# Fourteen dense node tiles moved from the cosine stage to the heads stage, and the dense tiles of three stages run as a longer pipeline

### What is the reference?

```python
edge_index = jnp.stack([src, dst])
x = _layernorm(x + _L0_gnn_ref(x, edge_index, ...), axis=-1)   # two mean convolutions with a leaky ReLU between, unit length
x = _layernorm(x + _L1_gnn_ref(x, edge_index, ...), axis=-1)   # h @ W + b, messages weighed by cosine similarity
x = _layernorm(x + _L2_gnn_ref(x, edge_index, ...), axis=-1)   # attention of four heads
x = _layernorm(x + _L3_gnn_ref(x, edge_index, ...), axis=-1)   # [x, mean of neighbours] @ W + b
```

### Which lines change?

The last 14 node tiles are taken out of the `RowsThird` of `cosine` (78 tiles become 64) and run by a `RowsThird` of their own in `heads`, about one event to each chunk. For its PSUM banks `heads` gives up two of the four that its projections rotated through. In `RowsThird` and `NodeSecond` each hand-over between VectorE and ScalarE is moved to a later event: the row statistics, the root and the final scaling of a tile are two events further apart in `RowsThird` (5 drain events for 3, ring of 5 for 4) and one in `NodeSecond` (5 for 4, ring of 4 for 3, in `second` six input buffers for five). Room for it in SBUF comes from single buffers: the input rows `x0` of `second` have one buffer for two and are loaded an iteration later, `b_from` reuses `a_src`, and a tile of `SlotMerge` is shared.

```diff
@@ NodeSecond @@
+    R = 4
-    def __init__(self, nc, m, ctx, x, x1, tiles):
+    def __init__(self, nc, m, ctx, x, x1, tiles, ring):
-        self.m, self.tiles = m, list(tiles)
+        self.m, self.tiles, self.X = m, list(tiles), ring
-        self.events = self.count + 4
+        self.events = self.count + 5
...
-        self.xt = sb("ns_xt", [LANES, 5, K, D])
+        self.xt = sb("ns_xt", [LANES, self.X, K, D])
...
-        self.xs, self.sq, self.x1t = sb("ns_xs", [LANES, 3, K, D]), sb("ns_sq", [LANES, K, D]), sb("ns_x1t", [LANES, 2, K, D])
-        self.ss, self.rlen = sb("ns_ss", [LANES, K]), sb("ns_rlen", [LANES, K])
+        self.xs, self.sq, self.x1t = sb("ns_xs", [LANES, self.R, K, D]), sb("ns_sq", [LANES, K, D]), sb("ns_x1t", [LANES, 2, K, D])
+        self.ss, self.rlen = sb("ns_ss", [LANES, K]), sb("ns_rlen", [LANES, 2, K])
...
                 act.copy(self.tcp[:, s, :], self.ps_t[:, 0:4 * LANES]).then_inc(self.copied, 1)
         if self.has(e - 3):
             act.wait_ge(self.sq_summed, e - 2)
-            act.activation(self.rlen[:, :], self.ss[:, :], ACT.Sqrt).then_inc(self.length, 1)
+            need(act, self.x_used, e - 4)
+            act.activation(self.rlen[:, (e - 3) % 2, :], self.ss[:, :], ACT.Sqrt).then_inc(self.length, 1)
...
         if self.has(e - 2):
             act.wait_ge(self.added, 2 * (e - 1))
             need(act, self.sq_summed, e - 2)
-            act.activation(self.sq[:, :, :], self.xs[:, (e - 2) % 3, :, :], ACT.Square).then_inc(self.squared, 1)
+            act.activation(self.sq[:, :, :], self.xs[:, (e - 2) % self.R, :, :], ACT.Square).then_inc(self.squared, 1)
+        if self.has(e - 5):
+            self.normalise(act, e - 5)
         if self.has(e - 4):
-            self.normalise(act, e - 4)
-        if self.has(e - 3):
-            act.wait_ge(self.var_ready, e - 2)
-            act.activation(self.rstd[:, (e - 3) % 2, :], self.var[:, :], ACT.Sqrt, bias=m.eps[0:LANES, 0:1], scale=1.0 / D
+            act.wait_ge(self.var_ready, e - 3)
+            need(act, self.x1_ready, e - 5)
+            act.activation(self.rstd[:, (e - 4) % 2, :], self.var[:, :], ACT.Sqrt, bias=m.eps[0:LANES, 0:1], scale=1.0 / D
                            ).then_inc(self.rooted, 1)
...
-        k = e - 3
-        done = Steps(vec, self.step, 7 * k)
-        if self.has(k):
+        done = Steps(vec, self.step, 6 * min(max(e - 4, 0), self.count) + min(max(e - 5, 0), self.count))
+        if self.has(e - 5):
+            k = e - 5
+            rstd, shift = self.rstd[:, k % 2, :], self.shift[:, k % 2, :]
+            vec.wait_ge(self.rooted, k + 1)
+            need(vec, self.x1_ready, k - 1)
+            done.did(vec.reciprocal(rstd, rstd))
+            vec.scalar_tensor_tensor(out=shift, in0=self.msum[:, :], scalar=-0.5, in1=rstd, op0=ALU.mult, op1=ALU.mult
+                                     ).then_inc(self.scale_ready, 1)
...
-        if self.has(k):
-            xs = self.xs[:, k % 3, :, :]
+        if self.has(e - 4):
+            k = e - 4
+            xs, rlen = self.xs[:, k % self.R, :, :], self.rlen[:, k % 2, :]
             vec.wait_ge(self.length, k + 1)
-            done.did(vec.tensor_scalar(self.rlen[:, :], self.rlen[:, :], 1e-12, None, ALU.max))
-            done.did(vec.reciprocal(self.rlen[:, :], self.rlen[:, :]))
...
-            done.did(vec.tensor_tensor(xs, xs, over_cols(self.rlen[:, :], LANES, K), ALU.mult))
-            vec.tensor_tensor(xs, xs, self.xt[:, k % 5, :, :], ALU.add).then_inc(self.x_used, 1)
+            vec.wait_ge(self.squared, k + 1)
...
             done.did(ins)
             need(vec, self.scale_ready, k)
+            need(vec, self.rooted, k)
             deviation(vec, done, self.st, self.msum[:, :], self.mdif[:, :], self.var[:, :]).then_inc(self.var_ready, 1)
-            vec.wait_ge(self.rooted, k + 1)
-            done.did(vec.reciprocal(self.rstd[:, k % 2, :], self.rstd[:, k % 2, :]))
-            vec.scalar_tensor_tensor(out=self.shift[:, k % 2, :], in0=self.msum[:, :], scalar=-0.5, in1=self.rstd[:, k % 2, :],
-                                     op0=ALU.mult, op1=ALU.mult).then_inc(self.scale_ready, 1)
@@ RowsThird @@
-    R = 4
+    R = 5
...
-        self.events = self.count + 3
+        self.events = self.count + 5
...
-        if self.has(e - 4):
-            self.keep(sp, e - 4)
+        if self.has(e - 6):
...
         if self.has(e - 2):
             k = e - 2
             p, cols, _ = self.shape(k)
+            act.wait_ge(self.var_ready, k + 1)
+            act.activation(self.r1[0:p, k % R, 0:cols], self.var[0:p, k % R, 0:cols], ACT.Sqrt, bias=eps[0:p, 0:1], scale=1.0 / D
+                           ).then_inc(self.rooted, 1)
+        if self.has(e - 4):
+            k = e - 4
+            p, cols, _ = self.shape(k)
             act.wait_ge(self.var2_ready, k + 1)
             act.activation(self.r2[0:p, k % R, 0:cols], self.r2[0:p, k % R, 0:cols], ACT.Sqrt, bias=eps[0:p, 0:1], scale=1.0 / D
                            ).then_inc(self.rooted2, 1)
-        if self.has(e - 3):
-            self.scalar_keep(act, e - 3)
-        if self.has(e - 1):
-            k = e - 1
-            p, cols, _ = self.shape(k)
-            act.wait_ge(self.var_ready, k + 1)
-            act.activation(self.r1[0:p, k % R, 0:cols], self.var[0:p, k % R, 0:cols], ACT.Sqrt, bias=eps[0:p, 0:1], scale=1.0 / D
-                           ).then_inc(self.rooted, 1)
+        if self.has(e - 5):
+            self.scalar_keep(act, e - 5)
...
-        if self.has(e - 3):
-            k = e - 3
+        if self.has(e - 5):
...
-        if self.has(e - 2):
-            k = e - 2
+        if self.has(e - 3):
+            k = e - 3
@@ SlotMerge @@
-        self.even, self.place, self.after_in = sb("mg_even", [P, W]), sb("mg_place", [P, W]), sb("mg_after_in", [P, 1])
+        self.even, self.place, self.after_in = self.ans[1], sb("mg_place", [P, W]), sb("mg_after_in", [P, 1])
@@ spread_phase, mean_phase @@
-        head = NodeSecond(nc, m, ctx, x, m.x1t[m.slots:, :], node_tiles)
+        head = NodeSecond(nc, m, ctx, x, m.x1t[m.slots:, :], node_tiles, 5)
...
-            x0, xs = sb("x0", [P, 2, G, D]), sb("xs", [P, G, D])
+            x0, xs = sb("x0", [P, G, D]), sb("xs", [P, G, D])
...
             def load_x0(c):
-                need(sp, x0_used, c - 1)
-                sp.dma_start(x0[:, c % 2, :, :], x0_dram[:, chunk(c), :]).then_inc(x0_in[c % 2], DMA)
+                need(sp, x0_used, c)
+                sp.dma_start(x0[:, :, :], x0_dram[:, chunk(c), :]).then_inc(x0_in, DMA)
...
                     load(t + AHEAD)
                     keep(t - 1)
                 if t < NCH:
                     keep_sums(t)
-                if second and t + 1 < NCH:
-                    load_x0(t + 1)
+                if second and t < NCH:
+                    load_x0(t)
@@ heads_phase @@
-def heads_phase(nc, m):
+def heads_phase(nc, m, node_tiles):
+
...
-        ps_t, ps_q = [bank("ps_t0"), bank("ps_t1")], [bank(f"ps_q{i}") for i in range(4)]
+        ps_t, ps_q = [bank("ps_t0"), bank("ps_t1")], [bank("ps_q0"), bank("ps_q1")]
+        tail = RowsThird(nc, m, ctx, [], node_tiles)
...
+                if t < NCH:
+                    for e in share(tail.events, t, NCH):
+                        tail.sync(sp, e)
+                if t >= 1:
                     sp.wait_ge(scan, G * t + 1)
                     sp.dma_start(slots(m.c2)[:, chunk(order[t - 1]), :], sums[:, (t - 1) % 2, :, :]).then_inc(sums_kept[(t - 1) % 2], DMA)
...
-                    need(pe, proj_copied, 2 * T * c + n - 3)
+                    need(pe, proj_copied, 2 * T * c + n - 1)
...
-                        ins = pe.matmul(ps_q[(2 * T * c + n) % 4][0:P, r * 256:r * 256 + 3 * D],
+                        ins = pe.matmul(ps_q[(2 * T * c + n) % 2][0:P, r * 256:r * 256 + 3 * D],
...
                 pe.wait_ge(turned, T * (c + 1))
                 pe.nop().then_inc(rows_used, 1)
                 project(c, T - 1)
+                for e in share(tail.events, c, NCH):
+                    tail.tensor(pe, e)
...
                         if q:
                             copy_projections(c, q - 1)
                     copy_projections(c, T - 1)
+                    for e in share(tail.events, c, NCH):
+                        tail.scalar(act, e)
...
                     own_rows(t)
                 if t >= 1:
                     messages(t - 1)
+                if t < NCH:
+                    for e in share(tail.events, t, NCH):
+                        tail.vector(vec, e)
@@ gnn_kernel @@
-        m.b_from, m.b_dst, m.b_pos, m.b_next, m.b_first_to = (
-            sb(n, [P, EC], I32) for n in ("b_from", "b_dst", "b_pos", "b_next", "b_first_to"))
+        m.b_dst, m.b_pos, m.b_next, m.b_first_to = (sb(n, [P, EC], I32) for n in ("b_dst", "b_pos", "b_next", "b_first_to"))
+        m.b_from = m.a_src
...
         mean_phase(nc, m, "second_", "second", (m.h1n,), beside=lambda own: (
```

(72 more changed lines are left out.)

8 lines of the change are left out of this document (4 added, 4 removed).

### What does the profiler show before the change?

The page is one execution under the profiler, slowest core; times in us unless marked ns, Lnnn a source line. Parts: engine busy times, 40 slices in busy tenths (PEclk is TensorE's granted clock), DMA queues, the critical chain, the costliest instruction groups (busy, mean ns, idle before and its releaser), DMA issues. The chain is left out here.

```text
span 6354.8 us, 55424 instructions
## 1 busy us (share of the span) xinstructions
PE 2387.7 (38%) x13505; PEld 2075.0 (33%) x13505; DVE 3742.1 (59%) x11627; ACT 2527.6 (40%) x5985; POOL 4169.4 (66%) x3941
## 2 busy tenths in 40 slices
PE   2455555236625454134334432343100024443541
PEld 1344444224424343134333332333100023443441
DVE  4555555656646777467777776566565534545552
ACT  1343343147723443156557665232222235551110
POOL 5777777476567551277777730777477776664776
PEclk8777777667756666566666666666555556665555
DMA  3333333223344543234333432444232224435330
GB/s 84 104 109 99 109 112 104 79 79 108 100 110 119 134 122 109 82 83 129 121 109 117 127 114 76 101 98 99 78 106 89 75 92 130 130 125 125 86 75 22
DMA packets 579481, 646.79 MB, mean 102 GB/s; under 512 B 425815, under 2 KB 445915, under 8 KB 579154
## 3 DMA queue, kind: packets, MB, share of 16 engines
q1 hardware_dynamic: 453266, 523.72, 26.3%
q0 software_dynamic: 125888, 119.48, 8.9%
HBM read 314.94 MB, written 338.42 MB: 103 GB/s over the span
## 5 line engine op out<-in xcount | busy, mean ns | idle before, releaser
L1494 POOL DMA_INDIRECT second_rows<-h1n,gnn_a_src x392 | 416.9, 1064 | 240.5 <-issue 119.6
L2312 POOL DMA_INDIRECT x3t<-third_rows_x3f,gnn_b_first_to x392 | 435.1, 1110 | 199.9 <-issue 123.2
L1505 POOL DMA_INDIRECT out<-last_out,gnn_a_to x392 | 418.3, 1067 | 198.4 <-issue 123.3
L1330 POOL DMA_INDIRECT h1n<-spread_rows,gnn_a_to x392 | 401.6, 1025 | 209.0 <-issue 120.2
L1914 POOL DMA_INDIRECT cosine_rows<-x1t,gnn_b_from x392 | 415.8, 1061 | 154.3 <-issue 119.5
L2322 POOL DMA_INDIRECT xsrc<-third_rows_x3e,gnn_b_pos x392 | 391.4, 999 | 189.3 <-issue 123.8
L1918 POOL DMA_INDIRECT cosine_rows<-x1a,gnn_b_dst x392 | 429.9, 1097 | 119.5 <-issue 119.5
L1499 POOL DMA_INDIRECT first_rows<-in_x,by_dst_a_dst x392 | 422.8, 1078 | 119.5 <-issue 119.5
L2149 POOL DMA_INDIRECT heads_rows<-x2t,gnn_b_next x392 | 408.7, 1043 | 133.2 <-issue 124.5
L1494 POOL DMA_INDIRECT first_rows<-in_x,gnn_a_src x392 | 412.5, 1052 | 119.3 <-issue 119.3
L834 PE MATMUL cosine_tl_ps_o<-gnn_wy,cosine_tl_tcp 128*125 128x128 f32 (+1 forms) x1192 | 237.5, 379 | 633.3 <-DVE cosine_tl_y L906 628.5
(11 more groups left out here) (531 smaller groups left out, 9791.2 us busy)
## 6 DMA issues: line engine op xcount, KB each, us to landing
first_nf_xt<-in_x SPq DMA_DIRECT2D x50, 500.0 KB
h1n<-first_nf_h1t SPq DMA_DIRECT2D x50, 500.0 KB
cosine_tl_xt<-x1t SPq DMA_DIRECT2D x50, 500.0 KB
x3t<-cosine_tl_x3t SPq DMA_DIRECT2D x50, 500.0 KB
third_rows_no_xt<-x3t SPq DMA_DIRECT2D x50, 500.0 KB
out<-third_rows_no_outt SPq DMA_DIRECT2D x50, 500.0 KB
spread_ns_xt<-in_x SPq DMA_DIRECT2D x31, 500.0 KB
x1t<-spread_ns_x1t SPq DMA_DIRECT2D x31, 500.0 KB
```

What stands on the lines that cost most here:

```text
L1330: pool.indirect_dma_start(out=m.h1n, out_offset=at(m.a_to[:, k:k + 1]), in_=rows[:, c % 3, j, :], in_offset=None, bounds_check=N - 1, oob_ ...
L1494: pool.indirect_dma_start(out=rows[:, h, j, 0:D], out_offset=None, in_=source_tables[0], in_offset=at(m.a_src[:, c * G + j:c * G + j + 1]) ...
L1505: pool.indirect_dma_start(out=source_tables[0], out_offset=at(m.a_to[:, c * G + j:c * G + j + 1]), in_=out[:, c % 2, j, :], in_offset=None ...
L2312: pool.indirect_dma_start(out=m.x3t, out_offset=at(m.b_first_to[:, k:k + 1]), in_=x3f[:, c % 2, j, :], in_offset=None, bounds_check=S + m. ...
```

### What were the times without the change?

| | |
|---|---|
| time, median of 3 runs | 6330.92 us (6328.17 to 6336.31) |
| profiled execution, its own time / span | 6356.96 us / 6354.8 us |
| mean granted TensorE clock | 0.646 of full speed |
| busy share: PE / VectorE / ScalarE / GpSimd | 38% / 59% / 40% / 66% |
| `spread` scatters, x392 | 1196.4 to 1790.7 us; busy 401.6 us, idle before them 209.0 us, of it issue 120.2 us |
| `second` gathers, x392 | 1804.1 to 2448.1 us; busy 416.9 us, idle 240.5 us, of it issue 119.6 us |
| `cosine` gathers, x784 | from 2648.7 us; busy 415.8 + 429.9 us, idle 154.3 + 119.5 us, of it issue 119.5 + 119.5 us |
| `heads` gathers, x392 | 3971.4 to 4503.6 us; busy 408.7 us, idle 133.2 us, of it issue 124.5 us |
| `third_rows` scatters, x392 | from 4581.2 us |
| VectorE busy, 2648 to 3703 us / 3703 to 3971 us | 725.03 us / 189.08 us |

### What was predicted before the run?

It took VectorE, with ScalarE handing values back, to bound cosine and second, and gathers to pace heads; -110, -80, -50 and +20 us summed to -220 us, less some for new waits: 6130 us, 8 in 10 between 6050 and 6215 us.

### What happened to the run time?

Change in run time: -0.75%.

The kernel after takes 6285.16 us (median of 4 runs, 6279.59 to 6289.42) against 6332.44 us before (median of 4 runs by now): ratio 0.9925, 95% interval 0.9908 to 0.9942. It is faster by about 47 us; 6130 us was forecast, with 6050 to 6215 us as the range.

A forecast was written before the change was run, and what follows sets the result against it.

The forecast's parts named there:

- the step that failed: Cosine, second, spread: a longer distance removes VectorE's root waits of 192.1 (nearly whole), 59.4 and 134.4 us (-50 us counted in spread).
- -110 us were forecast: Cosine stage: root wait of 192.1 us nearly removed, some 90 us of VectorE work moved out; -110 us.
- GpSimd's gathers as the bound behind it: Cosine stage: once VectorE's slack is gone, the 784 gathers at 1.4 us bound the stage.
- some 90 us, 6.5 us a tile: Cosine stage: VectorE work taken out with fourteen tiles: two additions, sixteen statistics and small steps each.
- about 100: Cosine stage: one chunk and the fix-up still follow the gathers, about 100 us.
- -80 and -50 us were forecast: Second: root waits and much of the length waits go, -80 us; spread: root wait over 31 tiles, -50 us.
- the sign that VectorE is the bound: Second stage: GpSimd waits 108.5 us for rows to be used and 136.9 us at the end, behind VectorE.
- +20 us were forecast: Heads stage: paced by its gathers, the 14 tiles fit beneath (some 90 and 120 us); +20 us.
- the causes named: Heads stage: a longer drain, some contention and the two lost PSUM banks make the +20 us.
- The strongest objection on record: Heads tiles delay gathers about 8 us per chunk, single x0 buffer stalls second, cosine keeps other waits; 6390 us, slower 0.04.

### Why was the prediction wrong?

The direction was right and the size was not: some 200 us were forecast, 47 us were measured.

**The main cause.** All of the gain is the move of fourteen node tiles out of the cosine stage; the longer pipeline of the dense tiles gave none. With the move alone and the old pipeline the kernel took 6279.47 us, 0.9895 of the kernel before (0.9875 to 0.9914), against 0.9925 with the whole change. The longer pipeline alone made the kernel slower, 1.0029 of before (1.0016 to 1.0042). So the step that failed is the one that counted VectorE's waits for ScalarE's roots as time that a longer distance gives back: 192.1 us in the cosine stage, 59.4 us in the second and 134.4 us in the spread stage.

**The cosine stage: -110 us were forecast, -79 us came.** The forecast took VectorE's wait of 192.1 us for the first root of a tile as removed nearly whole and GpSimd's gathers as the bound behind it. The wait left its line, but with the pipeline alone changed VectorE's waits in the stage summed to 358 us for 351 us, and the stage took 1330.3 us for 1322.7 us. The waits were moved, to the row buffers (156.0 us) and to the root of the edge part, whose rows the stage handles beside the tiles (70.3 us for 48.5). In a stretch of dense tiles VectorE is done with its part of a tile sooner than ScalarE (5.1 us of work a tile for 6.6), and waits for ScalarE again at every chunk, so what it does not wait for at one semaphore it waits for at the next. Leaving out 67.5 us of ScalarE's work in the kernel after shortened the stage by 43 us; leaving out 65.6 us of VectorE's shortened it by 12 us. What the move gives is near that: 14 tiles less are 93 us less ScalarE work (788.2 to 695.5 us) and 72 us less VectorE work (913.5 to 841.6 us, where the forecast had some 90 us, 6.5 us a tile). At the same rates these would be worth 59 and 13 us, an estimate, and with the move alone the stage was 82.6 us shorter, 5.9 us a tile. That the stage would become bound by the gathers was not reached: from one chunk to the next VectorE takes 84.5 us after (89.9 before), and GpSimd still idles 127.7 us at the end. Behind the last gather 150 us passed where the forecast had about 100. (The 784 gathers at 1.4 us and 100 us behind them make 1198 us, which is 125 us less than 1322.7 us; the forecast counted 110.)

**The ring.** The longer pipeline put the first and last step of a tile two events further apart and added one row buffer, five for four. These steps belong to the dense tiles of the cosine and heads stages, whose rows stand in a ring of buffers, and an event is one step of every engine through them. Before, VectorE took a buffer that ScalarE had finished two events ago; after, one that it finished one event ago, and 121.0 us of waiting turned up there. With seven buffers for five that wait went and the cosine stage took 1224.6 us for 1243.7 us, so the ring of five cost some 19 us. That kernel is also 15 us shorter in the cosine stage than the one with the move alone (1240.1 us), so a longer pipeline with room enough may be worth a little; with the old pipeline the larger ring was not run, and so it is not shown to which of the two the 15 us belong. Moving ScalarE's scaling one event later on top of the larger ring changed the time by little (6253.82 for 6261.76 us, intervals of the ratio 0.9839 to 0.9877 and 0.9852 to 0.9888, which overlap): ScalarE no longer waited 230 us for VectorE's step of the same event, but waited 207 us more for PE, which stood behind a product that waited for VectorE.

**The second and the spread stage: -80 and -50 us were forecast, +3.6 and +3.6 us came.** It is the same step: VectorE's wait was priced as time of the stage. In the spread stage its wait for ScalarE's root was 134.4 us before and 133.3 us after. There ScalarE and PE work in a loop: in each event of 13.66 us (one dense tile) ScalarE copies what PE turned, waits 2.08 us for PE's product, makes the two activations, and scales an old tile in 5.40 us, while PE does the next products. In the dense tiles of this stage before, ScalarE waited 126 us for PE and under 12 us for VectorE. When only ScalarE's order within the event was changed, the scaling put ahead of the activations, VectorE's wait at the root fell to 74.0 us, ScalarE's for PE grew to 155 us, and the stage grew by 22.2 us. The wait of an engine that does not set the pace told nothing of what the stage could gain. In the second stage VectorE's wait for ScalarE's length (81.8 us) left its line, that for the root was 70.5 us for 59.4, and that for the edge part's root grew from 12.1 to 76.2 us: 146.7 us in all for 153.3. GpSimd's waits there, which the forecast took as the sign that VectorE is the bound, stayed at 115.7 and 131.7 us (108.5 and 136.9 before). What does pace that stage was not tested.

**The heads stage: +20 us were forecast, +21 us came** (+19 us with the move alone). GpSimd's gathers took 539 us for 533 us, with VectorE busy 386 us and ScalarE 255 us beneath them; the rest is the drain behind the last gather, 92 us for 78 us. The size came out, but not quite from the causes named: no loss to the two PSUM banks was measured by itself. The strongest objection on record, that the tiles would hold up the gathers by 8 us in each chunk, did not happen; nor does any wait for the input rows that lost their second buffer stand among VectorE's ten longest waits in the second stage.

**Occupancy and pace.** The Trainium skill's page "Perfetto Trace Analysis", section "Identifying the Most-Contended Engine", says to take the engine of highest occupancy as the bottleneck and to optimise it first. In the cosine stage after the change that order is GpSimd 69%, VectorE 68%, ScalarE 56%. Between VectorE and ScalarE the runs differ from it: ScalarE's work was worth 43 us for 67.5 us, VectorE's 12 us for 65.6 us; less work on GpSimd was not run. The measurement decides: within a chunk the two engines take turns, and the stretch in which ScalarE is 90% busy (37.1 of 41.1 us in the chunk looked at) is not seen in a mean over the stage.

**What stays open.** Where the 18 us of loss with the pipeline alone come from is not shown by cause. By stage they are 3.9 us in the spread, 6.6 us in the second and 7.6 us in the cosine stage, but the second stage scatters by more than that between profiles (840.8 to 851.2 us with the longer pipeline). For the cosine stage the ring would be enough. In the spread stage PE waits 100.9 us for input rows after the change where it waited 13.8 us before; by the code a load now stands behind a later step of VectorE. Neither was undone by itself with all tiles in place.

### What carries over to other kernels?

Before counting a wait as a gain, ask which engine hardly waits in that stretch; its work, or what it waits for, sets the pace, and here the other engines' waits came back at the next semaphore when one was removed. A cheap test is to leave out the same few microseconds per tile on each engine in turn. When steps of a pipeline are set further apart, check every ring that spans them: here two events more with one buffer more put 121.0 us of waiting into the ring. And a change with two parts is to be costed and timed as two.

### What did the runs show of the hardware?

A wait of PE also slowed what came behind it, and the order of work chose which products paid. In the spread stage of the kernel before, PE stood still for 4.27 us in each event; the transposes and the four first products behind that wait (1.09 and 3.57 us) ran at a granted clock of 0.50, and the second layer's products, right behind them, at 0.99: 37 matmuls in 4.0 us. When ScalarE's scaling was put ahead of the activations on which PE waits, PE stood still for 5.43 us between the two layers instead. The next 25 matmuls, of the second layer, then ran at 0.50 for 5.5 us, and the transposes and first products, right behind them, at 1.00 (0.65 and 1.94 us). The Trainium skill's page "TensorE: Matmul & The Clock Gate", section "Part 1: The HAM clock gate", has the two levels as 1.2 and 2.4 GHz, with the lower one after idling; the rows at 0.50 and 1.00 agree with it.
